# The attention stage's loops over batches and turns written out on every engine

### What is the reference?

```python
x = x + _L0_attn_ref(_layernorm(x), ...)   # mamba: projections, conv, scan
x = x + _L0_ffn_ref(_layernorm(x), ...)    # fft, sparse product, ifft
x = x + _L1_attn_ref(_layernorm(x), ...)   # below
x = x + _L1_ffn_ref(_layernorm(x), ...)    # 8 experts, top 1

def _L1_attn_ref(x, Wq, Wk, Wv, Wo, rel_emb):
    q, k, v = ...                            # each (b, 16, t, 64)
    attn = einsum('bhtd,bhsd->bhts', q, k) * scale + bias
    attn = where(causal, -inf, attn)
    attn = softmax(attn, axis=-1)
    out = einsum('bhts,bhsd->bhtd', attn, v)
    return einsum('btf,ef->bte', out, Wo)
```

### Which lines change?

The `Fori` loops of the attention stage become Python loops, so every turn of every engine is written out, and batch and turn are constants in all waits and addresses. The order of the instructions in a turn is the same.

```diff
@@ window
-                        do[kind](b * TURNS + k + shift, arg, index, b - 1 if isinstance(k, int) and k == 0 else b)
+                        do[kind](b * TURNS + k + shift, arg, index, b - 1 if k == 0 else b)
@@ run_windows
-            with eng.Fori(0, BATCH - 1) as b:
-                with eng.Fori(1, TURNS - 1) as k:
+            for b in range(BATCH - 1):
+                for k in range(1, TURNS - 1):
                     window(name, do, b, k)
                 window(name, do, b, TURNS - 1, new_batch=True)
                 window(name, do, b + 1, 0)
-            with eng.Fori(1, TURNS - 1) as k:
+            for k in range(1, TURNS - 1):
                 window(name, do, BATCH - 1, k)
@@ sync
-            with sp.Fori(0, BATCH) as b:
+            for b in range(BATCH):
...
-                    if isinstance(turn, int):
+                    if turn == 0:
                         sp.wait_ge(s_mf, b * BMISC + 1)
                     else:
                         sp.wait_ge(s_mf, b * BMISC + TURNX + NHEAD + (turn - 1) * MISC + 3 + 2)
...
-                early(0)
-                main(0)
-                with sp.Fori(1, TURNS) as turn:
+                for turn in range(TURNS):
                     early(turn)
                     main(turn)
```

### What does the profiler show before the change?

The page is one execution under the profiler, slowest core; times in us unless marked ns, Lnnn a source line. Parts: engine busy times, 40 slices in busy tenths (PEclk is TensorE's granted clock), DMA queues, the critical chain, the costliest instruction groups (busy, mean ns, idle before and its releaser), DMA issues. The chain is left out here.

```text
span 2379.1 us, 40695 instructions
## 1 busy us (share of the span) xinstructions
PE 1960.6 (82%) x10738; PEld 1609.2 (68%) x10739; DVE 1494.2 (63%) x3450; ACT 1232.4 (52%) x2773; POOL 659.1 (28%) x765
## 2 busy tenths in 40 slices
PE   7787685469899889999889989889989870999991
PEld 4465473358778777778777778778778640888881
DVE  5566676347778877777877777877778753122212
ACT  2533422147667666667666667667667630233330
POOL 1112222223332332332332332332332315000005
PEclk9797897589999999999999999999999985999996
DMA  8000000042422422422422432432422205333225
GB/s 274 0 0 0 0 0 0 24 98 50 98 71 45 99 71 47 99 71 45 98 72 47 95 71 48 95 72 49 98 71 45 45 4 189 102 104 114 87 85 153
DMA packets 87254, 168.42 MB, mean 71 GB/s; under 512 B 18839, under 2 KB 62648, under 8 KB 85688
## 3 DMA queue, kind: packets, MB, share of 16 engines
q1 hardware_dynamic: 72648, 152.83, 24.9%
q0 software_dynamic: 3072, 8.39, 1.1%
q10 hardware_dynamic: 11376, 5.41, 0.9%
HBM read 134.21 MB, written 21.89 MB: 66 GB/s over the span
## 5 line engine op out<-in xcount | busy, mean ns | idle before, releaser
L898 POOL TENSOR_SCALAR probs<-probs,recip 128x128 f32<-128x128 f32 (+7 forms) x512 | 383.7, 751 | 930.8 <-DVE recip L1128 930.2
L1036 ACT ACTIVATE probs<-scores,low 128x128 f32<-128x128 f32 (+7 forms) x512 | 381.7, 746 | 138.5 <-DVE low L1123 78.1
L1123 DVE CUSTOM_DVE_ANT_0 scores<-scores,near 128x128 f32<-128x128 f32 (+7 forms) x512 | 390.2, 762 | 12.9 <-PE scores L951 6.1
L1044 ACT CAST pt_hi<-turned 128x512 fp32r<-128x512 f32 (+2 forms) x640 | 333.3, 521 | 120.1 <-PE turned L961 109.9
L1133 DVE TENSOR_TENSOR pt_lo<-turned,pt_hi 128x512 fp32r<-128x512 f32 (+2 forms) x640 | 385.2, 607 | 12.4 <-ACT pt_hi L1044 9.5
L961 PE MATMUL turned<-ident,probs 128*128 128x128 f32 x2304 | 383.3, 275 | 7.3 <-DVE pt_lo L1133 6.8
L980 PE MATMUL outs<-pt_hi,v 128*128 128x512 f32 (+2 forms) x640 | 283.6, 443 | 84.1 <-DVE o_t L1139 55.5
L961 PEld LDWEIGHTS turned<-ident,probs 128*128 128x128 f32 x2304 | 285.0, 141 | 60.3 <-DVE pt_lo L1133 18.7
L950 PE MATMUL scores<-k_hi,q 128*128 128x512 f32 (+2 forms) x768 | 285.4, 372 | 23.5 <-issue 14.7
L951 PE MATMUL scores<-k_lo,q 128*128 128x512 f32 (+2 forms) x768 | 264.9, 353 | 0.0
L981 PE MATMUL outs<-pt_lo,v 128*128 128x512 f32 (+2 forms) x640 | 235.8, 368 | 0.0
(11 more groups left out here) (223 smaller groups left out, 3556.5 us busy)
## 6 DMA issues: line engine op xcount, KB each, us to landing
weights<-in_w_moe SPq DMA_DIRECT2D x41, 2048.0 KB
k_hi<-k_hi SPq DMA_DIRECT2D x96, 256.0 KB, 2.9
k_lo<-k_lo SPq DMA_DIRECT2D x96, 256.0 KB, 4.3
w_raw<-in_w_qkv SPq DMA_DIRECT2D x16, 768.0 KB, 4.5
near<-bias_rows SPq DMA_DIRECT2D x64, 128.0 KB, 2.1
q_swap<-q SPq DMA_DIRECT2D x32, 256.0 KB, 4.9
q<-q SPq DMA_DIRECT2D x32, 256.0 KB, 4.2
q<-q_swap SPq DMA_DIRECT2D x32, 256.0 KB, 3.0
```

Of the source, the lines that this page charges most:

```text
L898: nc.gpsimd.tensor_scalar(rows[:], rows[:], recip[:, n:n + 1], 1.0, ALU.mult, ALU.mult).then_inc(s_nm, 1)
L1036: nc.scalar.activation(probs[g][r][:], scores[n % 2][:, 0:width], ACT.Exp, bias=low[:, n:n + 1], scale=-1.0, accum_out=total[:, n:n + 1]). ...
L1044: nc.scalar.copy(hi[:, cols], turned[m % 2][:, out]).then_inc(s_th, 1)
L1123: nc.vector.tensor_tensor_reduce(cols, cols, near[n // NB][:, SEQ - width:], 1.0, 3.0e38, ALU.add, ALU.min, low[:, n:n + 1]).then_inc(s_lo ...
```

### How fast was the old version?

| what | us |
|---|---|
| median of three runs | 2383.6 |
| lowest and highest run | 2371.97, 2388.55 |
| span of the profiled execution | 2379.1 |
| TensorE busy (products) | 1960.6, 82% |
| TensorE busy (weight loads) | 1609.2, 68% |
| VectorE busy | 1494.2, 63% |
| ScalarE busy | 1232.4, 52% |
| GpSimd busy | 659.1, 28% |

### Faster or slower?

Change in run time: -0.3%.

| | before | after |
|---|---|---|
| median of 20 runs, us | 2381.3 | 2374.08 |
| lowest and highest run, us | 2371.97, 2389.88 | 2368.35, 2386.8 |
| profiled span, us | 2379.1 | 2370.3 |
| instructions in the trace | 40695 | 35395 |
| weight casts w_hi, from the 2nd turn's to the 16th's, us | 1246.7 | 1242.5 |

The ratio is 0.997, with an interval of 0.9958 to 0.9982: about 7.2 us less, and surely more than nothing; 18.6 us were forecast. The interval of the ratio spans 4.3 to 10.0 us. One profiled execution differs from another of the same kernel by several us (see the lowest and highest runs), so the traces say where time went, and the medians how much.

The account below looks back on a forecast made before the run. It took TensorE as nearest to a bound in the attention stage, though with gaps. Jumps, clock dips and small gaps (15.6 us) plus SyncE's 3 us made 18.6 us, so 2383.6 became 2365 us, range 2342 to 2387 us.

Parts of the forecast that it names:

- The two jumps of the batch loop: Attention stage, batch loop's jumps back: removing them saves VectorE's 9.7 us of issue gaps plus 3 us for two clock dips.
- The seven small gaps ahead of the scores: TensorE's weight loads ahead of the scores: 11.7 us idle in nine gaps, less two of about 4.4, saves 2.9 us.
- SyncE issues w_raw: Mid-turn, behind wo: issuing 0.46 us sooner saves at most 6.4 us over 14 turns; 3 us taken.
- The gap in the middle of most turns: TensorE's product starts 4.25 us late behind w_raw's cast; no loop's gap, landing 4.6 us and cast 1.47 us stay.
- Registers spared elsewhere: Elsewhere than SyncE's issues: counted as nothing, since engines prepare waits while they are waiting.
- the rival: Straight code's fetches: a 5.6 us gap in each of 16 turns gives about 2462 us; slower by over 1%: 0.11.

### Why was the prediction wrong: the right gaps, taken too large?

The main cause of the measured gain (2381.3 to 2374.08 us, ratio 0.997) is that TensorE no longer stands still at the two jumps back of the compute engines' batch loop. From the product that waits for o_t to the first k projection of the next turn took 6.60 and 7.06 us there; written out it takes 3.18 us. The two differences sum to 7.3 us. From one turn's weight cast to the next, the two turns with such a jump fell from 91.7 and 92.2 us to 88.4 and 88.7, 6.8 us in all, while the other twelve turns between the second cast and the sixteenth took 1062.8 us before and 1065.4 after. That the 7.2 us of the medians come so close to these sums is in part luck: their interval is 4.3 to 10.0 us, and the fourteen turns together shortened by 4.2 us in the profiled execution. With both loops of the compute engines written out and SyncE left in its loops the kernel took 2373.26 us against 2381.71 (0.9973), and its twelve other turns took 1063.5 us in the profiled execution, no less than with all loops, so constants in place of registers gained nothing that shows there. With the batch loop put back into that kernel it took 2386.64 us (1.0017), and the stretch was back at 5.99 and 6.55 us. These 13.4 us are about twice the 6.2 us that the stretches differ by: the twelve other turns were 9.0 us longer too, and for that no run shows a cause.

The prediction was 2365 us, 18.6 us less than the 2383.6 us of the three runs then known. The direction held, and the time lies in the range of 2342 to 2387 us, but the gain was put at over twice what came. The step that failed is the pricing of gaps: idle time read off one engine's row, and issue time saved on another, were taken for time of the kernel. By its terms:

- *The two jumps of the batch loop cost VectorE's 9.7 us of gaps, and 3 us more for the clock.* The mechanism was right, the size wrong: 7.3 us by the stretch and 6.8 by the two turns, in place of 12.7. An idle row of one engine was taken for the delay of the kernel. VectorE waits 0.86 us at this place without any jump, and TensorE, the busiest engine, lost only 3.4 and 3.9 us in the stretch. Those include most of the lower clock behind the gap (a mean of 0.63 over 4 us, between the levels of 1.2 and 2.4 GHz), which the prediction added once more. The clock is back at the upper level about 1.3 us behind the stretch's end; a projection some 18 us behind its start is 4.2 and 4.5 us late, and the turns as a whole lose 3.3 and 3.5 us.
- *The seven small gaps ahead of the scores are worth 2.9 us.* They were worth nothing. At the turns' loop the stretch took 3.04 us, written out 3.18 us: the gap stood in place of waits that are there in any case.
- *SyncE issues w_raw, the next turn's raw weights, 0.46 us sooner behind wo in 14 turns, worth 3 us.* It does issue it some 0.4 us sooner, and nothing came of it. With SyncE alone written out the kernel took 2380.8 us against 2380.53. w_raw's way from issue to cast grew there from a mean of 4.60 to 5.13 us over twelve turns; TensorE's wait for o_t stayed (43.2 us, before 41.3). The pause was not on the path: the cast waits for the landing, and that came no sooner (from the first wo issue to the cast a mean of 6.23 us before and 6.39 there).
- *The gap in the middle of most turns stays.* Right: the eleven such gaps of TensorE from 600 us on sum to 32.6 us before and 35.4 after. Issuing w_raw a good 45 us earlier, with the loops kept, took 15.2 us off (2365.29 us), twice the change's gain.
- *Registers spared elsewhere are worth nothing; longer straight code might stall in each turn, for 2462 us.* Right, and the rival did not come: the trace has 5300 instructions less and the twelve turns without a batch jump did not shorten, and no gap of issue over 1.2 us is left on TensorE's weight loads between 700 and 1900 us. The reason given, that engines prepare waits while they are waiting, was not tested by itself.

One thing was not foreseen: writing out the batch loop alone gained nothing (2380.62 against 2380.53 us). The loop over the middle turns, free in the kernel before, then had gaps of its own at its jumps back, 4.15 and 2.65 us on VectorE and 1.72 us on ScalarE. A jump that goes can leave a gap at another, and the gain came only with both loops written out.

Why a jump waits is not shown by an experiment. What the trace shows is that packets move on the instruction queues while the engines stand still. The instruction queues of the kernel before (packets, MB, share of 16 engines), from 928 to 934 us, around the batch jump:

```profile
q14 instruction: 6, 0.05, 2.8%
q8 instruction: 2, 0.03, 2.4%
```

Eight packets in 6 us, as many as from 1287 to 1292 us at the second jump; from 662 to 666 us, at the turns' loop, there is none. With the batch loop alone written out, the turns' loop has four packets around each of its three gaps (662 to 670, 1024 to 1030 and 1734 to 1742 us, on one or both queues), but also four from 1378 to 1384 us at a jump without a gap. The Trainium skill, "Runtime: NRT & Kernel Launch", section "Instruction fetch mechanics", says that a taken branch to code outside the pages at hand forces a fetch before execution goes on. The packets and the gaps at the batch jump (3.72 us on TensorE) agree with it, but do not prove it. That the same turns' loop is free in one kernel and costs VectorE 4.15 us in another would need the place of the code in those pages, which no run here shows.

### What carries over to other kernels?

Price a gap by the stretch of the engine that sets the order, with the gap and at a place without it, and not by the idle row of the engine with the longest gap; a clock that falls behind the gap is then already counted, if the stretch reaches to where the clock is back. A whole turn, read the same way, shows what later waits give back. A jump back of a loop can cost nothing or some 4 us, and taking one out can bring another's cost to light, so look at each loop's jump in the trace and write out all of a nest or measure. An earlier issue of a load helps only by what its landing comes earlier: 0.4 us sooner gained nothing here, a good 45 us sooner 15.2 us.

### What did the runs show of the hardware that was not expected?

- Jumps back in one kernel differ: the batch loop's cost TensorE 3.4 and 3.9 us in the stretch, the turns' loop's nothing (3.04 us for the stretch against 3.18 written out).
- Code written out fetched no more: from 435 to 1930 us the instruction queues moved 0.85 + 0.72 = 1.57 MB before and 0.98 + 0.56 = 1.54 MB after.
- Written out, the stretch at a turn's boundary is a little longer than in the loops, 3.18 against 3.04 us, at nearly every boundary of both traces. Its cause is open.
